# Expert layer: 40 blocks of 128 rows in place of 24 blocks of 256

### Which function is being tuned?

```python
SL, BS, HS = (512, 4, 256); FF = 1024
E, RANK, TOPK = (8, 64, 2)
...
xr = x.reshape(T, hs)[tok]                 # 4096 rows, sorted by expert
for e in range(E):
    mask = (bin_ids == e).astype(xr.dtype)[:, None]
    h = jax.nn.gelu(xr @ w1A[e].T @ w1B[e], approximate=False)
    ye = h @ w2A[e].T @ w2B[e]
    out = out + mask * ye
y = jnp.zeros((T, hs), xr.dtype).at[tok].add(flat_w[order][:, None] * out)
```

### What was edited?

BLOCK goes from 256 to 128, so there are 40 blocks (20 duos) in place of 24 (12 duos). A matmul of `low`, `up` and `down` has 128 columns in place of 256; a group of `up` and `down` takes 4 slices of FF in place of 2, so that its tiles in PSUM stay as large and a duo has 2 groups in place of 4. A duo's rows and results are 256 KB each. SyncE's order is changed: the load of duo c now stands ahead of the store of duo c - 3, where it stood ahead of the store of duo c - 2 and behind that of c - 3. PE turns duo c + 1 ahead of the second group. The transpose of duo 0 and its `low` move in among the last projections of batch 2, with banks of their own. Each duo still has six weight gathers of unchanged size. The first duos' banks, buffers in SBUF and the routing arithmetic follow.

```diff
-BLOCK = 256
+BLOCK = 128
 BLOCKS = 2 * FFN_T // BLOCK + E
+HALF_GROUP = 512 // BLOCK
...
-            return dram[2 * BLOCK * c:2 * BLOCK * (c + 1), :].rearrange("(q p i) c -> p q (i c)", q=2, p=P)
+            return dram[2 * BLOCK * c:2 * BLOCK * (c + 1), :].rearrange("(q p) c -> p q c", q=2, p=P)
...
+            def store_duo(c):
+                sp.wait_ge(S["f_y"], 2 * c + 2)
+                sp.dma_start(duo_rows(y_dram, c), y_rows[c % 2]).then_inc(S[f"f_stored{c % 2}"], 16)
...
             load_duo(1)
-            for c in range(DUOS):
-                if c + 2 < DUOS:
-                    load_duo(c + 2)
-                sp.wait_ge(S["f_y"], 2 * c + 2)
-                sp.dma_start(duo_rows(y_dram, c), y_rows[c % 2]).then_inc(S[f"f_stored{c % 2}"], 16)
+            for c in range(2, DUOS + 2):
+                if c < DUOS:
+                    load_duo(c)
+                if c >= 3:
+                    store_duo(c - 3)
+            store_duo(DUOS - 1)
...
                 if c >= 2:
-                    pool.wait_ge(S["f_up"], 8 * (c - 1))
+                    pool.wait_ge(S["f_up"], 4 * (c - 1))
...
             for c in range(DUOS):
+                if c + 1 < DUOS:
+                    turned_rows(c + 1)
                 if c:
                     low_result(c - 1)
+                    result_rows(c - 1)
                 if c + 1 < DUOS:
-                    turned_rows(c + 1)
                     middle(c + 1)
-                if c:
-                    result_rows(c - 1)
...
                 chunk(b, CH, 0, P, True, False)
+                if b == NB - 2:
+                    turn_rows(0)
                 project(b, CH - 1, 1, 0, (0, 1))
                 project(b, CH - 1, 1, 1, (0, 1))
+                if b == NB - 2:
+                    pe.wait_ge(S["p1_ready"], 8 * C9 * (NB - 1))
+                    low(0)
                 project(b, CH, 0, 0, (0,), True)
...
             def up(c, g):
-                i = 4 * c + g
+                i = 2 * c + g
...
-                for j in range(2):
+                for j in range(HALF_GROUP):
                     for q in range(2):
                         r = slice(RANK * q, RANK * q + RANK)
+                        f = HALF_GROUP * g + j
                         ins = pe.matmul(ps[:, 2 * (i % 2) + q, BLOCK * j:BLOCK * j + BLOCK],
-                                        w1b_s[c % 2][r, P * (2 * g + j):P * (2 * g + j) + P], mid[c % 2][r, :],
-                                        start=True, stop=True)
+                                        w1b_s[c % 2][r, P * f:P * f + P], mid[c % 2][r, :], start=True, stop=True)
...
             def expert_layer():
-                pe.wait_ge(S["out_ready"], past(2 * C9 * (NB - 1)))
-                turn_rows(0)
-                low(0)
                 for c in range(DUOS):
-                    for g in range(4):
-                        up(c, g)
-                        if g == 3 and c:
-                            result(c - 1)
-                        if g:
-                            down(c, g - 1)
-                        elif c:
-                            down(c - 1, 3)
-                        if g == 1 and c + 1 < DUOS:
-                            turn_rows(c + 1)
-                        if g == 2 and c + 1 < DUOS:
-                            low(c + 1)
-                down(DUOS - 1, 3)
+                    up(c, 0)
+                    if c + 1 < DUOS:
+                        turn_rows(c + 1)
+                    if c:
+                        down(c - 1, 1)
+                    up(c, 1)
+                    if c:
+                        result(c - 1)
+                    down(c, 0)
+                    if c + 1 < DUOS:
+                        low(c + 1)
+                down(DUOS - 1, 1)
                 result(DUOS - 1)
```

More of the change, by code:

```diff
@@ L232, in build @@
         xd = [view([P, 4, D]) for _ in range(3)]
+        mid = [view([P, BLOCK]) for _ in range(2)]
         taken[0] = 14336
@@ L235, in build @@
         tc = view([P, TILES, P], BF16)
+        ended_at = taken[0]
         member_of, place_in, scratch = (view([P, E * ENTRIES]) for _ in range(3))
@@ L241, in build @@
         blocks_of, blocks_to, first_at = (view([P, E]) for _ in range(3))
-        block_f = view([P, BLOCKS])
-        low_rows = view([P, BLOCKS]).bitcast(mybir.dt.uint32)
-        up_rows = view([P, DUOS]).bitcast(mybir.dt.uint32)
+        block_f = sb("block_f", [P, BLOCKS])[:, :]
+        low_rows = sb("low_rows", [P, BLOCKS], mybir.dt.uint32)[:, :]
+        up_rows = sb("up_rows", [P, DUOS], mybir.dt.uint32)[:, :]
         assert taken[0] <= 18432
@@ L275, in build @@
         xd.append(flat_q.rearrange("p (n c) -> p n c", n=4))
-        rows_in = [t.rearrange("p (q n) -> p q n", q=2) for t in (flat_q, flat_k)]
-        rows_t = r_all
-        mid = [u_sb[:, 0, i, 0:BLOCK] for i in range(2)]
+        rows_in = [t[:, 0:2 * D].rearrange("p (q n) -> p q n", q=2) for t in (flat_q, flat_k)]
+        rows_t = c3
         hid = [prob[:, 0, 2 * i:2 * i + 2, :] for i in range(2)]
-        y_rows = [prob[:, 1, 2 * i:2 * i + 2, :] for i in range(2)]
+        y_rows = [prob[:, 1, i, :].rearrange("p (q n) -> p q n", q=2) for i in range(2)]
         y_t = d_sb[:, 0:BLOCK]
@@ L365, in past, with turn_bank, low_bank @@
             return n + 1
+        def turn_bank(c):
+            return 6 if c else 0
+        def low_bank(c):
+            return 4 + c % 2 if c else 3
         def plan():
@@ L859, in _ @@
                 batch(b, False)
-            for i in range(4 * DUOS):
+            for i in range(2 * DUOS):
                 for q in range(2):
@@ L1233, in entry_places @@
                 magic = 1.5 * 2.0 ** 23
-                rstep(dve.tensor_scalar(blocks_of, sums[:, E:2 * E], (BLOCK / 2 - 0.5) / BLOCK, magic, ALU.add, ALU.add))
+                rstep(dve.tensor_scalar(blocks_of, sums[:, E:2 * E], D / BLOCK, (BLOCK / 2 - 0.5) / BLOCK, ALU.mult, ALU.add))
+                rstep(dve.tensor_scalar(blocks_of, blocks_of, magic, None, ALU.add))
                 rstep(dve.tensor_scalar(blocks_of, blocks_of, -magic, None, ALU.add))
@@ L1245, in entry_places @@
                 shape = [P, BLOCKS, E]
-                ended = scratch[:, 0:BLOCKS * E].rearrange("p (b e) -> p b e", e=E)
+                ended = arena[:, ended_at:ended_at + BLOCKS * E].rearrange("p (b e) -> p b e", e=E)
                 rstep(dve.tensor_tensor(ended, con("iota_blocks").rearrange("p (b o) -> p b o", o=1).to_broadcast(shape),
@@ L1294, in sum_rows, with turned_rows, middle @@
                 ins.then_inc(S["c_done"], 1)
+            def turned_rows(c):
+                if c:
+                    dve.wait_ge(S["f_low"], c)
+                for k in range(2):
+                    dve.wait_ge(S["f_turned"], 2 * c + k + 1)
+                    dve.tensor_copy(rows_t[:, k, 0:2 * BLOCK], ps[:, turn_bank(c) + k, 0:2 * BLOCK]).then_inc(S["f_rows_t"], 1)
+            def middle(c):
+                dve.wait_ge(S["f_low"], c + 1)
+                dve.tensor_copy(mid[c % 2], ps[:, low_bank(c), 0:BLOCK]).then_inc(S["f_mid"], 1)
             def batch(b, last):
@@ L1330, in batch @@
                 normalise(b, CH, 1, 0, P)
+                if b == NB - 2:
+                    turned_rows(0)
                 text_out(b)
+                if b == NB - 2:
+                    middle(0)
                 assert last or count[0] == PER, count[0]
@@ L1362, in _ @@
                 batch(b, False)
-            def turned_rows(c):
-                if c:
[L1366 to L1373, removed]
             def low_result(c):
@@ L1385, in result_rows @@
                     dve.wait_ge(S["f_out"], 2 * c + q + 1)
-                    dve.tensor_copy(y_rows[c % 2][:, q, :], ps[:, 6 + q, :]).then_inc(S["f_y"], 1)
-            turned_rows(0)
-            middle(0)
+                    dve.tensor_copy(y_rows[c % 2][:, q, :], ps[:, 6 + q, 0:D]).then_inc(S["f_y"], 1)
             for c in range(DUOS):
+                if c + 1 < DUOS:
+                    turned_rows(c + 1)
                 if c:
                     low_result(c - 1)
+                    result_rows(c - 1)
                 if c + 1 < DUOS:
-                    turned_rows(c + 1)
                     middle(c + 1)
-                if c:
-                    result_rows(c - 1)
             low_result(DUOS - 1)
@@ L1812, in turn_rows @@
                     for q in range(2):
[L1813 to L1816, removed]
+                        ins = pe.transpose(ps[:, turn_bank(c) + k, P * q:P * q + P],
+                                           rows_in[c % 2][:, q, P * k:P * k + P], ident)
                     ins.then_inc(S["f_turned"], 1)
@@ L1825, in low @@
                     for q in range(2):
-                        ins = pe.matmul(ps[RANK * q:RANK * q + RANK, 4 + c % 2, 0:BLOCK],
+                        ins = pe.matmul(ps[RANK * q:RANK * q + RANK, low_bank(c), 0:BLOCK],
```

(43 more changed lines are left out.)

### What did one profiled run look like?

One profiled execution on the slowest core, in us unless ns is written; L12 is line 12 of the kernel. 1 busy time (PEld: TensorE's weight loads), 2 busy tenths in 40 slices (PEclk: granted clock), 3 DMA queues, 4 the chain that ended last, 5 costly groups with the idle time before them and its releaser, 6 DMA issues.

```text
span 1189.0 us, 22639 instructions
## 1 busy us (share of the span) xinstructions
PE 1048.9 (88%) x9696; PEld 569.7 (48%) x9696; DVE 725.7 (61%) x1193; ACT 530.4 (45%) x919; POOL 246.7 (21%) x349
## 2 busy tenths in 40 slices
PE   3679998998799988998889989988888889998998
PEld 0456443445564434456554334455555556533445
DVE  7769636784686357863964488722222368637884
ACT  1043564553425654542455555533333233564553
POOL 6413000000540000005630016213344130002310
PEclk9989999999889999998899999999999979999999
DMA  8000000012100001112020013335445320001322
GB/s 328 5 1 2 3 1 1 36 54 75 43 2 2 1 1 44 46 40 96 6 86 2 1 50 124 112 106 170 160 160 188 127 63 2 2 1 51 128 93 81
DMA packets 27919, 74.10 MB, mean 62 GB/s; under 512 B 5285, under 2 KB 6569, under 8 KB 27562
## 3 DMA queue, kind: packets, MB, share of 16 engines
q1 hardware_dynamic: 19754, 48.52, 11.3%
q0 software_dynamic: 8064, 24.13, 6.2%
HBM read 36.45 MB, written 36.18 MB: 61 GB/s over the span
## 4 chain that ended last, share of the span: by engine, by line
PE 66%; DVE 20%; ACT 5%; DMA 4%; issue 4%; SPq 0%; DVEq 0%; ACTq 0%
PE ps L1578 9%; PE ps L1738 9%; PE ps L1565 5%; PE ps L1534 5%; PE ps L1672 5%; PE ps L1511 4%; PE ps L1718 4%; PE ps L1722 3%; PE ps L1701 3%; DVE m3part L1043 3%; PE ps L1841 3%; DMA kl_bd<-rows_dram 2%; PE ps L1855 2%; DMA ql_bd<-rows_dram 2%; DVE m3part L1053 2%
## 5 line engine op out<-in xcount | busy, mean ns | idle before, releaser
L1125 DVE TENSOR_REDUCE m<-ps 128x16 bf16<-128x1024 f32 x132 | 160.7, 1217 | 80.1 <-PE ps L1672 79.9
L804 ACT ACTIVATE prob<-ps 128x512 f32<-128x512 f32 (+1 forms) x288 | 147.4, 560 | 116.7 <-PE ps L1701 99.4
L1578 PEld LDWEIGHTS ps<-arena 64*64 64x64 f32 x3840 | 122.2, 139 | 44.4 <-issue 23.1
L1578 PE MATMUL ps<-arena 64*64 64x64 f32 x3840 | 132.8, 224 | 10.2 <-ACT arena L739 6.0
L769 ACT ACTIVATE arena<-ps 128x512 f32<-128x512 f32 x96 | 57.0, 597 | 119.0 <-PE ps L1578 119.0
L1511 PE MATMUL ps<-coef_t,g 128*128 128x512 bf16 x256 | 89.3, 410 | 20.1 <-DVE m3part L1043 12.6
L1053 DVE TENSOR_REDUCE m3part<-ps 128x1 f32<-128x512 f32 x128 | 81.0, 683 | 37.8 <-PE ps L1511 37.8
L864 ACT ACTIVATE prob<-ps 128x512 f32<-128x512 f32 x96 | 52.0, 595 | 104.9 <-PE ps L1841 104.9
L749 ACT ACTIVATE prob<-ps 128x512 f32<-128x512 f32 x128 | 72.3, 596 | 43.4 <-PE ps L1534 42.6
L421 POOL TENSOR_TENSOR arena<-xb,sb_const 128x512 f32<-128x512 f32 x7 | 7.8, 1116 | 403.9 <-DMA xb<-x 403.6
L1534 PE MATMUL ps<-g,coef_t 128*128 128x512 bf16 x264 | 85.5, 383 | 6.7 <-DVE g L1069 3.6
(11 more groups left out here) (289 smaller groups left out, 1625.0 us busy)
## 6 DMA issues: line engine op xcount, KB each, us to landing
out<-out_sb SPq DMA_DIRECT2D x32, 512.0 KB, 2.6
rows_dram<-o_even SPq DMA_DIRECT2D x12, 512.0 KB, 7.4
y_dram<-prob SPq DMA_DIRECT2D x12, 512.0 KB, 3.2
arena<-out SPq DMA_DIRECT2D x6, 512.0 KB, 5.3
ql_bd<-rows_dram SPq DMA_DIRECT2D x6, 512.0 KB, 5.1
kl_bd<-rows_dram SPq DMA_DIRECT2D x6, 512.0 KB, 5.4
arena<-out SPq DMA_DIRECT2D x8, 256.0 KB, 3.0
out<-arena SPq DMA_DIRECT2D x8, 256.0 KB, 2.0
```

What stands on the lines that cost most here:

```text
L804: act.activation(p1[:, g, pp, 0:w], ps[:, 2 + pp % 2, 0:w], ACT.Exp).then_inc(S["p1_ready"], 1)
L1125: dve.tensor_reduce(m1[:, j, :], ps[:, 0:2, :].rearrange("p a (h c) -> p (a h) c", c=LM), AX.X, ALU.max).then_inc(S["s1m_used"], 4 if text ...
L1578: ins = pe.matmul(pinv_bank(i)[r, n, :], lhs[r, n, :], rhs[r, n, :], start=True, stop=True)
```

### What were the times without the change?

| | before |
|---|---|
| median of 3 runs | 1188.28 us |
| the profiled execution | 1190.94 us, span 1189.0 us |
| PE busy, whole span | 1048.9 us (88%) |
| expert layer, 784 to 946 us: PE busy | 138.93 us |
| the same: POOL busy | 56.69 us |
| the same: granted TensorE clock | 0.97 |
| the same: DMA share, rate | 0.47, 156 GB/s |
| issue to landing, rows 512 KB | 5.3 and 5.5 us |
| issue to landing, results 512 KB | 3.3 us |
| first `up` of the layer begins | 788.08 us |

### What was predicted before the run?

GpSimd's six gathers bound a pair at 7.5 us; seventeen more pairs from 798.6 end at 926, last work near 935 against 945.3: 10 us gained, less 1 for late landings, giving 1179 us, range 1172 to 1187.

### Faster or slower?

Change in run time: -0.85%.

The changed kernel takes 1181.03 us (median of 12 runs, 1178.53 to 1185.61) against 1191.31 us for the kernel before on the same chips: a ratio of 0.9915, 95% interval 0.9896 to 0.9935, about 10 us less. The profiled execution took 1183.11 us with a span of 1181.3 us, 7.7 us less than the span before. 7.0 us of that lie in the expert layer, whose last copy on VectorE ended at 945.3 us before (944.01 + 1.29) and ends at 938.3 now. One execution of a kernel differs from the next by some microseconds, so this one pair of traces need not show the whole 10 us.

What follows compares the result with a forecast made beforehand.

Steps and rivals of the forecast that it cites:

- the end, from the last gather to the last copy: End of the expert layer: the gathers end at 926 us, the last work on PE and VectorE near 935.
- What bound the layer before: Expert layer before: load waits behind a store, lands in 5.6 us; 13.4 us between loads, PE waiting about 2.2.
- What bounds it after: Expert layer after: GpSimd issues six weight gathers a pair, one every 1.25 us, so at least 7.5 us a pair.
- PE's work a pair: Expert layer on PE: work falls by about half to 5.6 to 6.8 us a pair, some 125 us for 20.
- The start: Start of the expert layer: up's second group waits until about 789 us; the third pair's gathers end near 798.6.
- The gather rings: Weight gathers through two buffers: 6.25 us, 5.2 to land, about 2.8 to the next down; 14.3 us for two pairs.
- late landings: Weight gathers in the expert layer: landings later than counted take 1 us off the 10 us gained.
- A ring of 8.3 us a pair: Rival in the expert layer: late landings at a higher DMA rate cost 14 us more, kernel 1192 us; no separate chance given.

### Why was the prediction right, and where its steps were off?

The forecast was 1179 us with a range of 1172 to 1187 and within 1% as the likeliest class; the time was 1181.03 us, 0.85% less than before. In what follows a pair is two blocks of rows, worked at a time; w1b are the weights of the step up to 1024, w2a those of the step down to 64 that follows it. What binds the layer before and after was forecast rightly, and the number is near, in part by luck. In the layer the forecast had 10 us gained, and the traces show 7.0: the gathers began 2.7 us late and lost 2.8 more on the way, while the end, from the last gather to the last copy, took 6.8 us where 9 were allowed. The medians differ by 10.3 us (1191.31 to 1181.03), the two traced executions by 7.8 (1190.94 to 1183.11); what the other 2.5 us are, no trace shows.

**What bound the layer before: right.** The forecast said that a ring (load behind a store, transpose, work, result, store) held each pair to 13.4 us, above PE's work. With nothing but the new order of loads and stores in the kernel of 256-row blocks, the time fell to 1168.04 us from 1190.5 (ratio 0.9805), PE was busy for 50.00 of 50 us, and a pair took 11.07 us.

**What bounds it after: right, and the main cause of the small gain.** The forecast said that GpSimd's six weight gathers a pair, one each 1.25 us, keep it from going below 7.5 us, whatever PE does. The trace has 65 issues in 81.2 us without a wait, while in ten pairs PE waits 14.8 us for w1b. With one gather of six left out a pair took 6.33 us and the kernel 1163.81 us; with the same bytes saved but six gathers kept it took 1182.92 us, while the DMA engines' rate fell from 246 to 208 GB/s (851 to 926 us). So the number of gathers sets the pace, and bytes don't. Nor were the DMA engines full: their share was 0.77 at 246 GB/s (851 to 926 us), and in the run with five gathers it was 0.80 at 252 GB/s (850 to 900 us).

The Trainium skill, "DMA: Bandwidth & Descriptors", section "Latency and other measured facts", puts the first byte of a DMA issued from GpSimd at about 1 us, for the time that the engine's cores take to emit it. The 0.94 us that a gather keeps GpSimd busy here are close to it, though no trace here shows the first byte itself, and this case adds that they are spent again for each gather. Its section "Anatomy of one DMA" gives about 2.0 us plus the bytes at 436 GB/s for a DMA from GpSimd, an estimate of 3.2 us for the 512 KB of w1b; here w1b took 4.2 us in its median while other transfers ran, so the measurement decides.

**Where the gain went.** The cause of the 10 us is the new order of loads and stores, less what the smaller blocks take back through GpSimd. The order is worth 22 us by itself. Blocks of 128 rows halve PE's work a pair, from 11.07 to some 5.7 us, but raise the pairs from 12 to 20 and with them the gathers from 72 to 120. 12 pairs at 11.07 us make 133 us; 20 at 7.5 make 150, 17 more. Measured, the smaller blocks with all that came with them lose 13 us on top of the order (1181.03 us against 1168.04 with the order alone). With one gather of six left out the loss is gone (1163.81 us). The other parts of the change were not all tried alone: the early start was, and is worth nothing; PE's new order of transposes and the larger groups were not. With the smaller blocks and the old order the kernel took 1227.73 us, so the smaller blocks bring no gain of their own.

**PE's work a pair: right.** Forecast 5.6 to 6.8 us; PE was busy for 57.85 us in ten pairs, and with five gathers for 45.38 of 50 us, the time of eight pairs at 6.25; that is 5.8 and 5.7 us a pair, at the low end. A group of up took 1.09 to 1.16 us for 16 records of 128 columns, where it was 1.06 for 8 of 256, so halving the columns of each matmul cost nearly nothing while the total was kept.

**The start: off by 2.7 us.** The forecast had the second pair's rows there at about 789 us and the third pair's six gathers done near 798.6. The rows came at 789.2, but PE had been idle for 2.87 us, and the next groups took 1.98 and 1.74 us in place of 1.16 and 1.09: the granted clock from 789.2 to 793.5 us was 0.60, a cost that the forecast did not have. The third pair's first w2a gather went out at 797.50 us, and its last gather was over at about 801.2. With the first pair's transpose and step down put back behind the last projection of batch 2, that w2a gather went out at 795.09, and the kernel took 1180.71 us, no more than with the early start. The early start won 2.1 us on PE and lost them behind the wait.

**The gather rings: the work behind the landing was mis-sized.** A w2a gather must wait until PE is done with the weights in its buffer, two pairs back. The forecast had this ring at 14.3 us for two pairs, 0.7 us under GpSimd's 15: 6.25 us to the w1b gather, 5.2 us to land, 2.8 us of work to the next w2a; and it took 1 us off for late landings. Twice the ring opened, to 16.1 us (805.00 to 821.12) and 16.6 us (828.62 to 845.25). The landings of w1b were 5.21 and 5.71 us, not far from the 5.2 of the sum, but PE had waited 2.85 and 3.41 us for them and then took 4.4 us for work forecast at 2.8, at a granted clock of 0.61. With 2.8 us of work the two rings would have been some 14.5 and 15.1 us, an estimate from these rows; so most of the loss is the clock's and not the landings'. GpSimd waited 1.43 us (at 821.12) and 1.95 us (at 845.25), 2.8 us more than its usual gaps. With half the bytes in the w2a gathers w1b took 5.79 and 5.44 us at the same two places, and the ring opened as well. The last copy was forecast for 935 us and ended at 938.3. A ring of 8.3 us a pair, the rival that would have made the kernel slower, didn't come about: from 803.75 to 926.45 us sixteen pairs took 7.67 us each.

### What carries over to other kernels?

Before a loop is cut into smaller rounds, count what each round pays whatever its size, engine by engine: here six gathers of 1.25 us on an engine that was busy for only a third of the layer before (56.69 of 162 us). Where one program issues loads and stores in order, look first whether a load waits behind a store that waits for the present round's result; moving it one store ahead, a change of a few lines, gained 22 us by itself, and the rest of the change took 13 of them back. And an early start is worth only what can follow it: if the next piece of data comes no sooner, the engine idles after the first piece instead of before it.

### What did the runs show of the hardware?

TensorE's clock made a wait dearer than its length. The windows of the kernel after, behind a wait of 2.85 us for w1b and around one of 3.41 us (busy us by engine, granted clock third from the end):

```profile
816.50:820.90 4.40, 4.40 (x38) 3.65 (x40) 0.80 (x3) 1.08 (x2) 2.58 (x3) 0.61 0.61 210
837.30:840.60 3.30, 0.00 (x0) 0.00 (x0) 0.27 (x1) 0.00 (x0) 2.62 (x3) 1.00 0.88 308
840.60:844.90 4.30, 4.27 (x37) 3.54 (x37) 0.78 (x2) 1.09 (x2) 2.10 (x3) 0.60 0.65 209
844.90:848.00 3.10, 3.05 (x46) 2.48 (x44) 1.05 (x3) 1.09 (x2) 2.14 (x3) 1.00 0.49 192
```

The granted clock is 0.60 in the stretch behind the wait, so most of it ran at 1.2 GHz, and 1.00 again in the next. The stretch of 789.2 to 793.5 us, behind the wait for duo 1's rows, also had 0.60. In the kernel with smaller blocks and the old order 15 of the 17 rounds from 804 us on had a wait of 2.14 to 4.08 us and a clock of 0.50 to 0.65 behind it, and a round took 10 us where I had counted 8.7. The Trainium skill, "TensorE: Matmul & The Clock Gate", section "HAM oscillation — how this bites in real kernels", describes such a loop, in which the wait for each piece of data is longer than its work and every piece starts at half clock; this kernel's rounds also start at half clock, but with waits that are shorter than PE's work, mostly 2.1 to 2.8 us in a round of 10.

The length of one wait alone didn't decide it. In the kernel with the smaller blocks and the old order the two other rounds, with waits of 1.65 and 1.75 us, kept 1.00. Between 851 and 926 us in the kernel after, where PE waited 2.29 us at most, the clock stayed at 1.00. And the kernel before had nine waits for rows of 1.67 to 2.36 us: behind 2.01, 2.36 and 2.17 us the clock was 0.55 to 0.57, and behind the six others, of which one was 2.30 us, it was 1.00. Two of its windows, behind the waits of 2.01 and 2.19 us:

```profile
814.80:818.60 3.80, 3.79 (x18) 2.88 (x20) 1.38 (x2) 0.01 (x1) 0.32 (x1) 0.55 0.60 222
829.70:833.70 4.00, 3.98 (x34) 2.63 (x34) 1.29 (x2) 1.09 (x2) 0.14 (x1) 1.00 0.53 183
```

What decides it was not tested.
